# Softmax attention: the eight rows written by one stack transfer, moved from adjacent partitions to partitions nine apart

## The diff under test

Each transfer still carries one part of the queries or keys, 8 dimensions of 8 heads, but dimension `d` of the pair `s` (0 to 8) goes to partition `9 d + s` and not to `8 s + d`. The queries and the keys are reordered alike, so each product of two partitions stays the same product and only its place in the sum changes. The numbers of transfers, bytes and instructions stay as they are, and so do the three partitions of the maxima.

```diff
             for n in range(PARTS):
                 for c in range(PARTS):
-                    row = PARTS * D * c + D * n
-                    eng.dma_start(k_stack[u % 4][row:row + D, :, :],
+                    eng.dma_start(k_stack[u % 4][PARTS * c + n:ROWS:PARTS * PARTS, :, :],
                                   parts[64 * (u % 2):64 * (u % 2) + 64, u // 2 % 2, 1, n, :]).then_inc(stacked[u % 2], 16)
...
                         for c in range(PARTS):
-                            row = PARTS * D * n + D * c
-                            sp.dma_start(q_stack[u % 4][row:row + D, :, :],
+                            sp.dma_start(q_stack[u % 4][PARTS * n + c:ROWS:PARTS * PARTS, :, :],
                                          parts[64 * f:64 * f + 64, b % 2, 0, n, :]).then_inc(stacked[f], 16)
```

## The computation

```python
# x: (16, 512, 128), 16 heads of 8
def _L0_attn_a_ref(x, W, b):
    qkv = jnp.einsum('btc,oc->bto', x, W) + b
    q, k, v = jnp.split(qkv, 3, axis=-1)
    q = q.reshape(B, T, H, D).transpose(0, 2, 1, 3)
    ...
    att = jnp.einsum('bhtd,bhsd->bhts', q, k) / math.sqrt(D)
    att = jnp.where(causal, att, -jnp.inf)
    att = jax.nn.softmax(att, axis=-1)
    y = jnp.einsum('bhts,bhsd->bhtd', att, v)
    return y.transpose(0, 2, 1, 3).reshape(B, T, C)

x = x + _L0_attn_a_ref(_layernorm(x, axis=-1), ...)
```

## Baseline

| | |
|---|---|
| median of 3 runs | 1620.27 us (1615.98 to 1623.11) |
| profiled execution | 1624.68 us, its span 1622.9 us |
| TensorE matmul (PE) busy | 1516.8 us, 93% |
| VectorE (DVE) busy | 1210.8 us, 75% |
| ScalarE (ACT) busy | 895.3 us, 55% |
| GpSimd (POOL) busy | 361.5 us, 22% |
| queue of SyncE (q1) | 77780 packets, 80.62 MB, 25.9% of 16 DMA engines |
| chain that ended last | PE 75%, DVE 7%, DMA 5%, SPq 4%, ACT 4% |

### Profiler output for the unedited kernel

The page is one execution under the profiler, slowest core; times in us unless marked ns, Lnnn a source line. Parts: engine busy times, 40 slices in busy tenths (PEclk is TensorE's granted clock), DMA queues, the critical chain, the costliest instruction groups (busy, mean ns, idle before and its releaser), DMA issues.

```text
span 1622.9 us, 43979 instructions
## 1 busy us (share of the span) xinstructions
PE 1516.8 (93%) x16999; PEld 919.5 (57%) x16999; DVE 1210.8 (75%) x4155; ACT 895.3 (55%) x1452; POOL 361.5 (22%) x532
## 2 busy tenths in 40 slices
PE   2998999999999998899998999999999996999999
PEld 0343444444444444466665567777777765666666
DVE  1987988989999987588887466666666665888885
ACT  1376777767777776444443355555555552444442
POOL 3243444534444443200001000000000000100000
PEclk9999999999999999899999999999999998999999
DMA  4645534354444340232232100000000000233332
GB/s 80 111 76 86 92 65 67 64 66 63 72 66 73 69 69 2 53 78 66 66 78 53 27 3 3 3 3 3 3 3 4 3 3 13 67 104 78 89 95 78
DMA packets 80461, 85.11 MB, mean 52 GB/s; under 512 B 12188, under 2 KB 62332, under 8 KB 80252
## 3 DMA queue, kind: packets, MB, share of 16 engines
q1 hardware_dynamic: 77780, 80.62, 25.9%
q10 hardware_dynamic: 2472, 1.67, 0.6%
HBM read 5.87 MB, written 4.19 MB: 6 GB/s over the span
## 4 chain that ended last, share of the span: by engine, by line
PE 75%; DVE 7%; DMA 5%; SPq 4%; ACT 4%; issue 3%; POOL 2%; ACTq 0%; DVEq 0%; POOLq 0%
PE f_ps_gate L1197 8%; PE f_ps_out L1210 8%; PE f_ps_up L1200 8%; PE ps_pv L765 6%; PE l_ps_attn L1691 6%; PE ps_max L701 5%; PE ps_exp L727 4%; PE l_ps_feat L1646 4%; PE l_ps_pv L1714 4%; DMA q_stack<-max_rows 3%; DMA k_stack<-parts 2%; DVE probs L577 2%; SPq L388 2%; SPq L362 2%; PE f_ps_turn L1177 2%
## 5 line engine op out<-in xcount | busy, mean ns | idle before, releaser
L577 DVE CUSTOM_DVE_ANT_0 probs<-ps_max,mask_neg 128x512 bf16<-128x512 f32 (+3 forms) x1024 | 449.0, 483 | 80.6 <-PE ps_max L701 80.2
L493 ACT ACTIVATE probs<-ps_exp 128x512 f32<-128x512 f32 x640 | 349.7, 601 | 165.0 <-PE ps_exp L727 153.5
L701 PE MATMUL ps_max<-k_stack,q_stack 72*128 72x512 bf16 (+3 forms) x1024 | 258.5, 317 | 30.3 <-DMA k_stack<-parts 15.6
L727 PE MATMUL ps_exp<-q_stack,k_stack 75*128 75x512 bf16 (+3 forms) x1024 | 250.4, 309 | 15.6 <-DMA q_stack<-max_rows 11.6
L1503 DVE TENSOR_TENSOR l_attn<-l_ps_attn,causal 128x1024 f32<-128x1024 f32 x128 | 156.7, 1224 | 139.2 <-PE l_ps_attn L1691 137.5
L1210 PEld LDWEIGHTS f_ps_out<-w_down,f_hidden 128*128 128x128 f32 x1280 | 168.0, 192 | 77.0 <-issue 76.5
L1016 ACT ACTIVATE f_silu<-f_ps_gate 128x512 f32<-128x512 f32 x160 | 95.6, 597 | 161.3 <-PE f_ps_gate L1197 160.8
L701 PEld LDWEIGHTS ps_max<-k_stack,q_stack 72*128 72x128 bf16 x1024 | 81.4, 100 | 181.7 <-DVE row_max L577 107.4
L449 POOL TENSOR_SCALAR_AFFINE_SELECT probs<-probs 128x768 f32<-128x768 f32 x128 | 111.2, 868 | 287.2 <-ACT probs L493 287.2
L1120 DVE TENSOR_TENSOR f_hidden<-f_ps_up,f_silu 128x512 f32<-128x512 f32 x160 | 110.0, 688 | 83.6 <-PE f_ps_up L1200 54.8
L765 PE MATMUL ps_pv<-probs,v_aug 128*32 128x512 f32 (+3 forms) x2048 | 169.0, 449 | 1.4 <-POOL probs L452 0.7
(11 more groups left out here) (153 smaller groups left out, 2179.7 us busy)
## 6 DMA issues: line engine op xcount, KB each, us to landing
f_coef_all<-f_coef_rows SPq DMA_DIRECT2D x256, 128.0 KB, 2.4
q_stack<-parts SPq DMA_DIRECT2D x288, 64.0 KB
k_stack<-parts SPq DMA_DIRECT2D x279, 64.0 KB
out_x<-x_all SPq DMA_DIRECT2D x3, 1024.0 KB, 5.9
x_all<-in_L_attn_a_x SPq DMA_DIRECT2D x3, 256.0 KB, 10.9
q_stack<-max_rows ACTq DMA_DIRECT2D x32, 24.0 KB
k_stack<-parts ACTq DMA_DIRECT2D x9, 64.0 KB
out_x<-x_all SPq DMA_DIRECT2D x1, 512.0 KB, 4.3
```

The costliest lines, as they stand in the source:

```text
L493: act.activation(dst, src, ACT.Exp, scale=SCALE).then_inc(exp_done, 1)
L577: return dve.tensor_tensor_reduce(summed_rows((PP * p + n) % 3)[:, col:col + w], bank[:, col:col + w], g.mask_neg[:, T - w:T], 1.0, LOWEST ...
L701: return pe.matmul(bank[:, col:col + 128 * (j + 1)], qs[0:ROWS, hl, 128 * j:128 * j + 128], ks[0:ROWS, hl, 0:128 * (j + 1)], start=True, s ...
L727: return pe.matmul(bank[:, col:col + T - 128 * j], ks[0:MROWS, hl, 128 * j:128 * j + 128], qs[0:MROWS, hl, 128 * j:T], start=True, stop=True)
```

## Measured

New time over old: 0.9881, so faster.

| | before | after |
|---|---|---|
| median | 1619.8 us (1615.98 to 1623.11, 4 runs) | 1598.59 us (1596.31 to 1599.52, 4 runs) |
| ratio | | 0.9881, 95% interval 0.9851 to 0.9911 |
| profiled execution | 1624.68 us | 1598.26 us |

A forecast was written before the change was run, and what follows sets the result against it. Until about 640 us TensorE was taken as nearly always busy, with small transfer losses on the chain of waits. Savings of about 10, 9 and 4 us make 23, less 2 us, so 1599 us, range 1584 to 1615.

The forecast's parts named there:

- a clash at the target and not a shortage of issue: Softmax stage's backlog of stack transfers: target partitions clash; issue would allow 100 GB/s, the backlog moves 71 GB/s.
- the start for 10 us: First unit's stacks: about 10 of the last transfer's 13.26 us from issue to landing would be saved.
- the landing, put at 3 us: At the start, some 3 us of the last stack transfer's 13.26 us would be left for landing.
- the waits for the maxima for 9 of 11.6 us: Later in the softmax stage, about 9 of TensorE's 11.6 us of waits for the small maxima transfers would go.
- the clock for 4 us: At four later waits, where the granted clock falls to 0.91 and 0.66, about 1 us each would be saved.
- 2 us for waits that VectorE would end: Deduction from the 23 us sum: 2 us for waits that VectorE then ends.
- The strongest way to the other side: Sources or fixed packet cost hold transfers; nothing lands earlier, shifted loads cost a few us: 1624 us; slower given 0.05.

## Afterwards

### Why the prediction was right

The prediction had the direction, the mechanism and, at 1599 us, the time (1598.59 us), but the sizes of its three main terms were all off, and that they came out so close together is partly luck. The main cause of the gain: each stack transfer had been writing eight adjacent partitions, and its writes clashed at the target. Spread over partitions nine apart, a packet of 1 KB takes 57.8 ns in the mean and not 103.8 ns, so the stack transfers of the softmax stage keep up with the rate at which they are issued, and TensorE no longer waits for a backlog of them: its waits for key stacks and for the row maxima fell from 27.2 to 7.3 us. The same 71 GB/s between 40 and 640 us take a DMA share of 0.26 and not 0.45.

**It said that the loss is a clash at the target and not a shortage of issue.** That held. With only the transfers left in the kernel and two queues issuing, rows 1 apart moved 81 GB/s, 2 apart 106, 4 apart 146, 8 apart 107, 9 apart 156 and 16 apart 119. Sources, sizes of packets and issue are the same in all six, so the target decides, and not by distance: 8 is as poor as 2, and 4 is nearly as good as 9. In the whole kernel, where one queue issues nearly all of them, rows 8 apart came within 3 us of rows 4 apart (1599.76 against 1596.79 us on the same chip), so the difference shows clearly only where two queues issue together. The port map in the Trainium skill, "SBUF — State Buffer", section "Door 1: The DMA port swizzle", gives these rows 2, 4, 8, 4, 8 and 4 ports. The rates agree with it in order, though not in proportion (81 to 156 GB/s for 2 to 8 ports). No trace names the ports, so that the clash is one at ports is argued from this order and not shown.

**It took the start for 10 us.** This term was too large. The first unit's last key transfer landed 5.05 us after its issue, before the change 13.26 us, and it was issued 0.5 us later; TensorE's wait fell from 15.0 to 7.3 us, so the term was worth 7.7 us. The step that failed was the landing, put at 3 us. At the start two queues issue at once, each 64 KB in some 0.65 us, which is about 200 GB/s by estimate; the kernel after moves 153 GB/s between 21 and 33 us (before, 77), about what spread transfers move at best when alone (156 GB/s). So a short backlog stays. With the new order in the first two of 32 units alone the kernel was 7 us quicker than before, 0.9948 (0.9926 to 0.9971).

**It took the waits for the maxima for 9 of 11.6 us.** All 11.6 us went; none is listed after the change. With the new order in all but the first two units the kernel was 8.2 us quicker, on another chip, also 0.9948 (0.993 to 0.9965). The two parts together, 1.04%, are the whole change's 1.05% on the second chip. These 8.2 us hold the clock's gain, too.

**It took the clock for 4 us, 1 us at each of four waits.** This term was too small. TensorE's five waits for the maxima lasted 4.7, 1.1, 2.0, 2.7 and 1.3 us, and its granted clock fell during or right after the three longest of them and not at the other two. The three stretches of the kernel before, with the falls in them (length; busy us and instructions of PE, PEld, DVE, ACT, POOL; PEclk, DMA share, GB/s):

```profile
128.00:138.00 10.00, 7.81 (x40) 3.46 (x41) 3.78 (x21) 4.37 (x8) 2.26 (x3) 0.66 0.66 107
278.00:284.00 6.00, 5.38 (x29) 2.20 (x29) 3.36 (x16) 3.47 (x6) 2.28 (x4) 0.72 0.23 47
353.00:363.00 10.00, 8.68 (x41) 3.59 (x41) 4.68 (x25) 4.67 (x9) 3.69 (x6) 0.66 0.39 57
```

In the kernel after the clock is 1.00 in all three. What these stretches lack of a full clock adds up to 8.5 us (10 x 0.34, 6 x 0.28, 10 x 0.34), the most that the falls can have cost. The second alone makes 1.7 us, which the rows of 0.91 and 0.66 that the prediction went by also give (4 x 0.09 and 4 x 0.34), and not 1 us. With the start left as it was and the backlog gone, TensorE's matmuls were busy for 1510.8 us; before it was 1516.8 us. So this term was worth 6 to 8.5 us in the profiled executions.

**It took off 2 us for waits that VectorE would end.** TensorE's waits of the first matmul for VectorE's row maxima rose from 13.7 to 14.2 us only.

**The sum was nearer than its terms, which is luck.** Between the two profiled executions the span fell by 26.4 us: 8.8 us of TensorE's busy time and 17.6 us of its idle time, of which the DMA waits made 19.9 us less and other waits 2.3 us more (`ps_exp` for ScalarE from 3.8 to 5.4 us, for one). The medians differ by 21.2 us on the first chip and by 16.9 us on another (1614.68 to 1597.77 us), and the forecast was 21 us. The terms were read from one execution of 1624.68 us, 4.9 us above the median of its chip (1619.8 us), and set against the median. The kernel before varies by itself, 1611.55 to 1621.63 us over 13 runs on one chip; the kernel with only the start left as it was varies nearly as much, 1602.76 to 1610.74 us over 10, so no run shows that the spread comes from the backlog. How much of the 11.6 us an execution at the median has is not measured.

**The strongest way to the other side, transfers held by their sources or by a fixed cost per packet,** fell with the six rates above, and with the mean of 57.8 ns where packets of the same size and sources took 103.8 ns.

### What to carry to other kernels

When a transfer writes few partitions, compare its GB/s and the DMA share of a busy stretch with those of a free one: fewer bytes at a higher share was the mark of the clash here (71 GB/s at 0.58 against 97 at 0.36). A contraction does not care in which order its rows stand, so the rows of one transfer can be laid apart for nothing; choose the distance by a measurement with all the queues that will issue, and not by its size. From two queues 4 and 9 were good, and 8 and 16 were not; from one, anything but adjacent rows was good enough. What it is worth is read from TensorE's waits for the last transfer of a burst and for small ones behind it, and from what the granted clock does after them: nearly all the other stack transfers landed before TensorE wanted them, before the change too (two waits for key stacks, 15.0 and 0.6 us).

### What the runs showed of the hardware

SyncE's queue issued a transfer of 64 KB each 0.65 us, which allows about 100 GB/s, and alone it reached 91 to 94 GB/s with every distance but 1. With adjacent rows it reached 65 GB/s.

In the bursts of stack transfers alone the DMA share never passed 0.54, even with both queues issuing: it was 0.48 to 0.54 at 81 GB/s as at 156. The Trainium skill, "DMA: Bandwidth & Descriptors", section "Why a DMA increments its semaphore by 16 and not by 1", has a transfer use the largest number of engines, up to 16, that divides the outermost dimension of both sides, which is 8 for 64 source and 8 target partitions. The shares near 0.5 agree with 8 of 16 engines, though 0.54 is a little more than half; the traces do not name the engines.

A transfer of 24 KB on another queue, to three partitions that no stack transfer writes, took 8.80 us behind the backlog (7.93 to 11.42 us at the five that TensorE waited for) and dropped out of the chain without it: a queue of its own did not shield it. Nor was it slow itself. The one of 8.80 us was issued at 269.78 us, its first packet started 6.6 us later, and its 24 packets were through within 1.0 us; in the kernel after, the one issued at 270.54 us started its first packet after 1.4 us. Until it started, the packets of the other queue's transfers went on.
